# Six score visits a step instead of eight, and a new order of the engines around them

**Profile.** The page is one execution under the profiler, slowest core; times in us unless marked ns, Lnnn a source line. Parts: engine busy times, 40 slices in busy tenths (PEclk is TensorE's granted clock), DMA queues, the critical chain, the costliest instruction groups (busy, mean ns, idle before and its releaser), DMA issues.

```text
span 1418.0 us, 24008 instructions
## 1 busy us (share of the span) xinstructions
PE 1253.3 (88%) x7256; PEld 865.8 (61%) x7256; DVE 840.7 (59%) x2166; ACT 585.6 (41%) x1387; POOL 326.4 (23%) x487
## 2 busy tenths in 40 slices
PE   1588888888999999999999999999987729999995
PEld 0455555555666666666666666666655618888884
DVE  4465666666676766676666666656665633444443
ACT  1255555545555555545555555455542002111110
POOL 2211112111223323223232222212221630111111
PEclk7789999999999999999999999999997959999998
DMA  5311111111121212221211122112154962565630
GB/s 198 120 65 57 64 56 63 63 38 53 66 70 56 70 58 82 66 67 63 70 63 63 60 65 77 52 59 74 59 177 159 310 213 100 194 223 196 215 117 17
DMA packets 99118, 139.55 MB, mean 98 GB/s; under 512 B 9848, under 2 KB 71162, under 8 KB 98808
## 3 DMA queue, kind: packets, MB, share of 16 engines
q1 hardware_dynamic: 90504, 113.81, 24.5%
q10 hardware_dynamic: 4464, 16.25, 2.8%
q0 software_dynamic: 4096, 8.82, 1.6%
HBM read 94.76 MB, written 48.00 MB: 101 GB/s over the span
## 4 chain that ended last, share of the span: by engine, by line
PE 73%; issue 8%; DVE 7%; ACT 4%; DMA 3%; POOL 2%; SPq 1%; DVEq 0%; POOLq 0%; ACTq 0%
PE Z L668 17%; PE SC L650 15%; PE Z L814 8%; PE SC L788 8%; PE XA L693 6%; PE XA L622 5%; PE XB L622 4%; ACT E L849 4%; PE XA L632 4%; PE XB L632 4%; DVE vs L1032 2%; DVE V L1042 1%; DMA out<-th 1%; PE XB L677 1%; POOL slots_s L1412 1%
## 5 line engine op out<-in xcount | busy, mean ns | idle before, releaser
L849 ACT ACTIVATE E<-SC,nm 128x512 f32<-128x512 f32 (+7 forms) x512 | 376.4, 738 | 425.2 <-DVE nm L1054 423.6
L1054 DVE CUSTOM_DVE_ANT_0 SC<-SC,mask 128x512 f32<-128x512 f32 (+7 forms) x512 | 379.0, 780 | 279.7 <-PE SC L650 279.4
L650 PE MATMUL SC<-XQ,XK 64*128 64x512 f32 (+3 forms) x2304 | 286.0, 371 | 49.9 <-ACT E L849 45.9
L668 PE MATMUL Z<-E,vs 128*64 128x512 f32 (+3 forms) x1536 | 273.2, 498 | 22.4 <-DVE vs L1032 22.3
L650 PEld LDWEIGHTS SC<-XQ,XK 64*128 64x128 f32 x2304 | 187.7, 190 | 150.9 <-issue 136.4
L668 PEld LDWEIGHTS Z<-E,vs 128*64 128x64 f32 x1536 | 101.2, 138 | 163.4 <-issue 114.1
L814 PE MATMUL Z<-W,hh 128*128 128x256 f32 x512 | 114.9, 383 | 2.2 <-DVE yb L1275 2.2
L788 PE MATMUL SC<-bT,W 128*128 128x256 f32 x512 | 114.4, 383 | 0.0
L814 PEld LDWEIGHTS Z<-W,hh 128*128 128x128 f32 x512 | 97.4, 193 | 15.5 <-DVE yb L1275 2.6
L788 PEld LDWEIGHTS SC<-bT,W 128*128 128x128 f32 x512 | 98.5, 193 | 13.4
L849 ACT ACTIVATION_READ_ACCUMULATOR E<-SC,nm 128x1 f32 x512 | 99.5, 194 | 0.0
(11 more groups left out here) (193 smaller groups left out, 1718.6 us busy)
## 6 DMA issues: line engine op xcount, KB each, us to landing
W<-in_w SPq DMA_DIRECT2D x32, 1024.0 KB, 8.6
z_s<-zs ACTq DMA_DIRECT2D x31, 512.0 KB, 2.6
zt<-z_s SPq DMA_DIRECT2D x24, 512.0 KB, 3.8
W<-in_wqk SPq DMA_DIRECT2D x33, 257.0 KB, 2.8
slots_s<-zt SPq DMA_DIRECT2D x16, 520.0 KB, 4.0
xb<-slots_s SPq DMA_DIRECT2D x16, 520.0 KB, 3.8
xb<-xh_s SPq DMA_DIRECT2D x24, 256.0 KB, 4.5
Wv<-in_wv SPq DMA_DIRECT2D x17, 256.0 KB, 2.7
```

Source lines behind the costliest of these rows:

```text
L650: last = pe.matmul(SC[h][:, at:at + z - a], XK[rows, ap, kp, lo:lo + P], XQ[rows, ap, qp, a:z], start=(t == 0), stop=(t == 2))
L668: last = pe.matmul(Z[DH * h:DH * h + DH, a:z], vs[:, kb, DH * h:DH * h + DH], E[:, h, EOFF[kb] + a - lo:EOFF[kb] + z - lo], start=(kb == 0 ...
L849: act.activation(E[:, h, EOFF[kb]:EOFF[kb + 1]], SC[h][:, at:at + S - lo], ACT.Exp, bias=nm[:, h, kb:kb + 1], scale=-1.0, accum_out=rs[:, ...
L1054: dve.tensor_tensor_reduce(SC[h][:, at:at + S - lo], SC[h][:, at:at + S - lo], mask[:, 0:S - lo], 1.0, BIG, ALU.add, ALU.min, nm[:, h, kb: ...
```

**Old kernel.**

| | us |
|---|---|
| time, median of 3 (lowest, highest) | 1421.41 (1420.43, 1422.74) |
| the profiled execution: its time / its span | 1419.77 / 1418.0 |
| busy, of the span: TensorE | 1253.3 (88%) |
| VectorE | 840.7 (59%) |
| ScalarE | 585.6 (41%) |
| GpSimd | 326.4 (23%) |
| TensorE busy from 500 to 700 us, granted clock 1.00 | 193.83 of 200 |
| TensorE busy from 70 to 300 us, granted clock 0.92 | 199.96 of 230 |
| TensorE busy from 1010 us to the end | 342.26 of 408 |

**Reference program.**

```python
h = _layernorm(x) * (1 + ca) + sa
normed = h * rsqrt(mean(h * h) + EPS)
q, k, v = split(normed @ W_qkv.T + b_qkv)          # 16 heads of 64
scores = einsum('bhqd,bhkd->bhqk', q, k)
scores = where(causal_mask, -inf, scores)
attn = softmax(scores, axis=-2)
x = x + ga * (einsum('bhqk,bkhd->bqhd', attn, v) @ W_o.T + b_o)
h = _layernorm(x) * (1 + cb) + sb
x = x + gb * expert_layer(h)                       # gate, capacity 256, 16 experts, ReLU
```

**Modification.** Scores of blocks 4 and 5 are issued together, and so are those of 6 and 7: a step has six visits where it had eight. Their columns in PSUM and what they wait for stay. The q piece of a step is projected ahead of the late weighing and no longer behind it; both value pieces go into the last visit, and the second weighing sits behind the scores of 5. On ScalarE, the q piece's copy goes ahead of the copy of `Z`, and the layer norm's Square ahead of the copies of k and q. On VectorE, the layer norm's `xnb` goes ahead of `pt`, `xn2` ahead of reduction 3, reductions 4 and 5 follow each other, as do 6 and 7, and in every second step the late values are scaled ahead of the last value piece.

```diff
 PIECES = [
-    {0: [("q", 0)], 2: [("k", 0), ("q", 1)], 4: [("k", 1)], 6: [("v", 0)], 7: [("v", 1)]},
+    {0: [("q", 0)], 2: [("k", 0), ("q", 1)], 4: [("k", 1)], 5: [("v", 0), ("v", 1)]},
...
+VISITS = [(0,), (1,), (2,), (3,), (4, 5), (6, 7)]
+COLUMN = [0, P, 2 * P, 3 * P, 0, 5 * P, 2 * P, 7 * P]
...
-WEIGH_AT = {3: 0, 5: 1}
-SCALE_AT = {2: 0, 4: 1}
+WEIGH_IN = {3: 0, 4: 1}
...
# TensorE
-                for kb in range(TPB):
+                for v, visit in enumerate(VISITS):
                     if st.has("att"):
-                        score(kb)
-                    if st.has("late") and kb == 0:
+                        for kb in visit:
+                            score(kb)
+                    if st.has("post") and v == 5:
+                        bank = aux("b")
+                        for c in range(NC):
+                            last = pe.matmul(bank[:, 0:NE], h2T[:, c, :], wg[:, c, :], ...)
+                        last.then_inc(auxb_full, 1)
+                    if st.has("proj"):
+                        for piece in PIECES[pp].get(v, ()):
+                            project(*piece)
+                    if st.has("late") and v == 0:
                         weigh(LATE)
-                    if st.has("att") and kb in WEIGH_AT:
-                        weigh(WEIGH_AT[kb])
-                    if st.has("post") and kb == 1:
+                    if st.has("post") and v == 1:
...
-                    if st.has("post") and kb == 5:
+                    if st.has("post") and v == 4:
                         transpose_tile(h2[:, pp, :], "b", "h2")
...
+                    if st.has("att") and v in WEIGH_IN:
+                        weigh(WEIGH_IN[v])
+                    if st.has("ln") and v == 5:
                         transpose_tile(hn, "a", "hn")
# ScalarE, the order of a step
+                for v, visit in enumerate(VISITS):
+                    if st.has("post") and v == 5:
+                        ... h2T <- XB
+                    if st.has("att"):
+                        for kb in visit:
+                            exponentials(kb)
+                    if st.has("ln") and v == 2:
+                        ... Square of ha
+                    for kind, half in PIECES[pp].get(v, ()) if st.has("proj") else ():
+                        if kind != "v":
+                            take(kind, half)
+                    if st.has("late") and v == 0:
...
# VectorE, the order of a step (conditions left out)
+    reduce(0); stats(xln); reduce(1); take_low("q", 0); xnb; pt
+    reduce(2); stats(x1); scale_values(0); xn2
+    reduce(3); take_low("k", 0); take_low("q", 1); lms; scale_values(1)
+    reduce(4); reduce(5); hn; take_low("k", 1)
+    reduce(6); reduce(7); logits; take_values(first)
+    scale_values(LATE) if pp == 0; take_values(second); scale_values(LATE) if pp == 1; hTl
-    reduce(0); stats(xln); reduce(1); take_low("q", 0); pt; xnb
-    reduce(2); stats(x1); scale_values(0)
-    reduce(3); take_low("k", 0); take_low("q", 1); xn2
-    reduce(4); lms; scale_values(1); reduce(5); take_low("k", 1)
-    reduce(6); hn; logits; reduce(7); take_values(first)
-    take_values(second); scale_values(LATE); hTl
```

More of the change, by code:

```diff
@@ L102 @@
 PIECES = [
-    {0: [("q", 0)], 2: [("k", 0), ("q", 1)], 4: [("k", 1)], 6: [("v", 0)], 7: [("v", 1)]},
-    {0: [("q", 0)], 2: [("k", 0), ("q", 1)], 4: [("k", 1)], 6: [("v", 2)], 7: [("v", 3)]},
-]
+    {0: [("q", 0)], 2: [("k", 0), ("q", 1)], 4: [("k", 1)], 5: [("v", 0), ("v", 1)]},
+    {0: [("q", 0)], 2: [("k", 0), ("q", 1)], 4: [("k", 1)], 5: [("v", 2), ("v", 3)]},
+]
+VISITS = [(0,), (1,), (2,), (3,), (4, 5), (6, 7)]
+COLUMN = [0, P, 2 * P, 3 * P, 0, 5 * P, 2 * P, 7 * P]
 SETS = [(0, 1), (2, 3), (4, 5, 6, 7)]
-WEIGH_AT = {3: 0, 5: 1}
-SCALE_AT = {2: 0, 4: 1}
+WEIGH_IN = {3: 0, 4: 1}
 LATE = 2
@@ L645, in score @@
                     for n, (a, z) in enumerate(spans):
-                        at = a if kb < 4 else a - HALF + (kb % 2) * HALF
+                        at = COLUMN[kb] + a - lo
                         for t, (kp, qp) in enumerate(((0, 0), (0, 1), (1, 0))):
@@ L678, in transpose_tile @@
                     last.then_inc(auxa_full if which == "a" else auxb_full, 1)
-                for kb in range(TPB):
+                for v, visit in enumerate(VISITS):
                     if st.has("att"):
-                        score(kb)
-                    if st.has("late") and kb == 0:
+                        for kb in visit:
[3 more added lines that the diff above has]
+                        for c in range(NC):
+                            last = pe.matmul(bank[:, 0:NE], h2T[:, c, :], wg[:, c, :], start=(c == 0), stop=(c == NC - 1))
+                        last.then_inc(auxb_full, 1)
[3 more added lines that the diff above has]
+                    if st.has("late") and v == 0:
                         weigh(LATE)
-                    if st.has("att") and kb in WEIGH_AT:
-                        weigh(WEIGH_AT[kb])
-                    if st.has("post") and kb == 1:
+                    if st.has("post") and v == 1:
                         if isinstance(st.b, int) and st.b == 1:
@@ L694, in step @@
                         last.then_inc(auxa_full, 1)
-                    if st.has("proj"):
-                        for piece in PIECES[pp].get(kb, ()):
-                            project(*piece)
-                    if st.has("post") and kb == 5:
+                    if st.has("post") and v == 4:
                         transpose_tile(h2[:, pp, :], "b", "h2")
[L700 to L705, removed]
+                    if st.has("att") and v in WEIGH_IN:
+                        weigh(WEIGH_IN[v])
+                    if st.has("ln") and v == 5:
                         transpose_tile(hn, "a", "hn")
@@ L839, in step, with exponentials @@
                 pp, ap = st.pp, st.att_par
-                for kb in range(TPB):
-                    if st.has("att"):
[L842 to L852, removed]
+                def exponentials(kb):
+                    lo = kb * P
+                    at = COLUMN[kb]
+                    for h in range(2):
+                        if h == 0:
+                            act.wait_ge(s["pv"], st.of("pv", st.has("late") if kb in SETS[LATE] else 0))
+                        act.wait_ge(negmax_done[h], st.of("negmax", kb + 1))
+                        act.activation(E[:, h, EOFF[kb]:EOFF[kb + 1]], SC[h][:, at:at + S - lo], ACT.Exp,
+                                       bias=nm[:, h, kb:kb + 1], scale=-1.0,
+                                       accum_out=rs[:, kb, h:h + 1]).then_inc(exp_done[h], 1)
@@ new lines, in take @@
+                def take(kind, half):
+                    which, use = piece_use(st, (kind, half))
+                    bank, full, at_ = ((XB, auxb_full, st.of("auxb", use)) if which == "b" else
+                                       (XA, auxa_full, st.of("auxa", use)))
+                    act.wait_ge(full, at_)
+                    if kind == "q" and half == 0:
+                        act.wait_ge(s["wsplit"], st.of("wsplit", 1))
+                    x, k = (XQ, 0) if kind == "q" else (XK, 1)
+                    act.activation(x[:, pp, 0, half * HALF:(half + 1) * HALF], bank[:, :], ACT.Identity,
+                                   bias=qkb[:, pp, k:k + 1], scale=-1.0 if k else 1.0).then_inc(s["hi"], 1)
@@ new lines, in step @@
+                for v, visit in enumerate(VISITS):
+                    if st.has("post") and v == 5:
+                        act.wait_ge(auxb_full, st.of("auxb", turn_use(st)))
+                        act.activation(h2T[:, :, :], XB[:, 0:D].rearrange("p (c t) -> p c t", c=NC), ACT.Copy).then_inc(auxb_free, 1)
+                    if st.has("att"):
+                        for kb in visit:
+                            exponentials(kb)
+                    if st.has("ln") and v == 2:
+                        act.wait_ge(s["h"], st.of("h", 1))
+                        act.activation(xnb[:, :], ha[:, :], ACT.Square, accum_out=lss[:, :]).then_inc(s["ss"], 1)
+                    for kind, half in PIECES[pp].get(v, ()) if st.has("proj") else ():
+                        if kind != "v":
+                            take(kind, half)
+                    if st.has("late") and v == 0:
@@ L1044, in take_values @@
                                       bvB[:, bass.ds(st.j * CV, CV)].unsqueeze(1).broadcast_to([P, 2, CV]), ALU.add).then_inc(free, 1)
[L1046 to L1087, removed]
-                            dve.tensor_scalar(lms[:, :], lss[:, :], 1.0 / D, RMS_EPS, ALU.mult, ALU.add).then_inc(s["ms"], 1)
-                        if kb == 6:
-                            dve.wait_ge(s["rr"], st.of("rr", 1))
-                            dve.wait_ge(auxa_full, st.n("auxa"))
-                            dve.tensor_scalar(hn[:, :], ha[:, :], lrr[:, :], None, ALU.mult).then_inc(s["hn"], 1)
-                    if st.has("post"):
-                        if kb == 2:
```

(105 more changed lines are left out.)

**Effect.** Change in run time: -1.6%.

The changed kernel takes 1399.5 us (median of 4 runs, 1395.31 to 1402.89) where the kernel before takes 1421.64; the ratio is 0.984, with a 95% interval of 0.981 to 0.988. It is 22 us faster. The profiled execution took 1402.89 us with a span of 1401.1 us, 16.9 us under the span before (1418.0).

What follows compares the result with a forecast made beforehand. TensorE was taken to bound the attention steps, busy about 97% with every part running. Terms summed to 21 to 27 us off; with part back as waits, 19 us was taken: 1402 us, range 1389 to 1417.

Steps and rivals of the forecast that it cites:

- Joining visits saves a fixed part of each: TensorE score visits: fixed part 0.41 us, 0.06 hidden; two fewer visits save 0.5 to 0.7 us a step, 16 to 22 us.
- Filling the wait for the late values is worth 0: Step start: filling the 0.79 us wait gains 0, since block 1's scores need block 0's second exponential.
- The q piece waits for the bank beside it: Every second step start: q piece waits for the subtraction emptying its neighbour bank, about 0.15 us, 2 us in all.
- The wait ahead of the first weighing: Layer norm's subtraction ahead of output projection's addition: 0.33 us wait before first weighing mostly goes, 7 us over 23 steps.
- Something comes back: Whole kernel: of the 21 to 27 us sum, part should return as waits, so 19 us off is taken.
- The strongest other side: VectorE's reductions 4 and 5 delay scores 6 and 7 some 1.3 us a step: loss about 20 us, 1440; slower 0.11.

**Why the prediction was right.**

The forecast was 1402 us (1389 to 1417), and 1399.5 was measured. The main cause is the one named, joining the score visits: 22.0 us less from the scores of 4 to the next step, over 31 steps. But one step of the reasoning was incomplete, and one term was twice too large; that the total came out so close is in part luck, told below.

**Joining visits saves a fixed part of each: right in size, wrong as a sufficient cause.** The forecast was 0.5 to 0.7 us a step from joining; the stretch from the scores of 4 to the next step lost 0.71. With the visits split again and the rest of the change kept, the kernel took 1423.7 us (8.2 us of them lie from the scores of 6 to the next step, beyond the time before, in part as waits that this mix adds). But with the visits joined and nothing else changed it took 1422.9 us: the prediction credited the joined visits alone and did not ask what then comes sooner. It was the second weighing, for which the values were not yet scaled (0.16 us), and the last value piece, whose bank still held the logits (0.40 us). With the scaling ahead of reduction 4 and the gate's product ahead of the value pieces, joining gave 1400.2 us. Main cause, then: joined visits plus these two moves, 19.1 of the 22.0 us by the traces, 0.62 us a step. The other 2.9 us, for which the forecast had no term, lie where the changed kernel has the h2 transpose right behind the k piece.

**What the fixed part is.** The steps without an output projection show it. The kernel before in one of them, start and duration:

```profile
85.45 0.62 PE L650 MATMUL SC<-XQ,XK 64*128 64x256 f32 x6
86.00 0.39 PE L632 MATMUL XA<-Wvh,hTh 128*128 128x256 f32 x1
...
87.39 0.28 PE L632 MATMUL XA<-Wvh,hTl 128*128 128x256 f32 x1
87.60 0.55 PE L650 MATMUL SC<-XQ,XK 64*128 64x128 f32 x6
88.08 0.39 PE L632 MATMUL XB<-Wvh,hTh 128*128 128x256 f32 x1
88.30 0.28 PE L632 MATMUL XB<-Wvl,hTh 128*128 128x256 f32 x1
```

and the changed kernel:

```profile
88.14 0.91 PE L653 MATMUL SC<-XQ,XK 64*128 64x256 f32 x12
88.98 0.39 PE L635 MATMUL XA<-Wvh,hTh 128*128 128x256 f32 x1
...
90.37 0.28 PE L635 MATMUL XA<-Wvh,hTl 128*128 128x256 f32 x1
90.49 0.28 PE L635 MATMUL XB<-Wvh,hTh 128*128 128x256 f32 x1
90.60 0.28 PE L635 MATMUL XB<-Wvl,hTh 128*128 128x256 f32 x1
```

Before, the stretch from the scores of 6 to the next step has visits 6 and 7 at 0.55 and 0.48 us, 0.21 us from the last product of one value piece to the scores of 7 (0.12 between the products of a piece), and 0.22 us behind the first product of the next. Joined they are one visit of 0.84 us, and the two value pieces follow each other at 0.12. That is 0.19, 0.09 and 0.10 us: 0.38 of the 0.40 saved. So in this stretch only half of the saving is in the visits themselves, where the forecast had put all of it. The loss sits where the shape of the tile changes: scores use 64x128 tiles, weighing 128x64, all else 128x128. A step with all parts had 18 such changes and has 14. The Trainium skill, TensorEngine Tiling (Array Packing), Key Properties, says that changing the tiling mode, not just the tile, drains TensorE; these gaps agree with it, and so does the 0.14 us a step by which the changed kernel, with the transpose next to the k piece, is shorter from 4 to 6 than the joined kernel with the two waits taken away. A check from the split kernel: there the transpose has moved too, but the stretch from 4 to 6 keeps its 5 changes of shape, and it keeps its 6.10 us. No run changed the shapes alone, so that the shape is the reason is argued and not shown.

**Filling the wait for the late values is worth 0: right, but for 0.5 us.** The forecast was that the stretch from the first scores to those of block 1 keeps its length, since those wait for block 0's exponentials. At every second step it stayed at 5.70 us. With the q piece alone put back behind the late weighing, its copy on ScalarE included, 10.6 us of waits returned and the kernel took 1390.7 us, not more than the changed one (1.8 of the 8.8 us between them is this stretch; 4.8 us of the traces' difference lie where the clock falls). Only in three steps without a layer norm did the filled wait shorten the stretch, from 6.79 to 6.62 us.

**The q piece waits for the bank beside it: right.** Forecast 0.15 us at every second step, 2 us; measured 0.18 us at each such step with all parts, 1.8 us over all steps. But this stretch grew by 3.9 us. The other 2.1 us are also there in each run with joined visits and the old place of the q piece (192.1 to 192.2 us against 190.1): in most of the long steps the first scores now come 0.11 us behind the start of VectorE's copy of the last value piece, where they came 0.34 us behind it, and VectorE's work from there on, with the 1.73 us scaling, is no shorter. Part of the gain is a wait moved across the step's border.

**The wait ahead of the first weighing: right in cause, mis-sized.** Forecast: 0.33 us in 23 steps, 7 us, from VectorE doing the layer norm's subtraction ahead of the output projection's addition. The cause was confirmed: with the addition first again, and nothing else changed back, the kernel took 1402.7 us and the wait of 0.32 us came back. But it was there in 7 steps only, every second one of the 14 that have both `ln` and `post`, at 0.49 us each: 3.4 us. One timeline was read as if it stood for all steps.

**Something comes back: right in amount, not shown as waits throughout.** The forecast of 19 us off left 2 to 8 us of its sum for this. The start of the step gave back 2.1 us beyond the 1.8 us of the q piece, and the profiled execution 3.9 us more at the lower clock, which is not shown to come from the change. Here lies the luck: the term for the first weighing was 3 to 4 us too large, the stretch with the transpose brought 2.9 us that had no term, and the two nearly cancel.

**The strongest other side did not occur.** It was that the exponentials of 5 come too late for the scores of 6 and 7. In a step of the changed kernel they end 1.2 us ahead of them (ScalarE's last, from 623.61, is through at 624.28, the scores go at 625.50), as forecast:

```profile
623.61 0.59 ACT L853 ACTIVATE E<-SC,nm 128x384 f32<-128x384 f32 x1
624.07 0.21 ACT L853 ACTIVATION_READ_ACCUMULATOR E<-SC,nm 128x1 f32 x1
```

**What to carry to other kernels.**

Where a full TensorE changes between kinds of matmul, count the changes: here each one taken out went with about 0.2 us (0.38 us for two, in the rows above), and no list of waits shows it, only the starts of successive instructions. When work is pulled together, ask at once what now comes sooner and whether its operands and its bank are ready; the join alone brought nothing, and with two small moves 21 us. A wait that ends before another chain does is hardly worth filling, and a term must be multiplied by the steps in which the trace shows it, not by all that have the instruction.

**What was not expected of the hardware.**

The same scaling of 128x512 values took 0.69 us at one step's end and 1.73 us at the next, where GpSimd computed on the value weights meanwhile (from 599.30, 1.28 us). In the changed kernel:

```profile
599.30 1.28 POOL L1347 TENSOR_TENSOR Wvl<-Wv,Wvh 128x512 fp32r<-128x512 f32 x1
599.41 1.73 DVE L1043 TENSOR_TENSOR vs<-V,ri 128x512 f32<-128x512 f32 x1
...
629.45 0.69 DVE L1043 TENSOR_TENSOR vs<-V,ri 128x512 f32<-128x512 f32 x1
```

It is so in all 32 scalings of late values: 16 overlap the GpSimd work by 1.0 to 1.2 us and take 1.55 to 1.73 us, and the 16 that do not take 0.69. The 1 us is most of what makes every second step's start the long one (6.9 against 5.7 us). No run moved the GpSimd work, so that it is the cause is read from the traces alone. And runs of one program differed by 7.6 us with the granted clock of the whole run (0.940 to 0.945), where TensorE has an idle stretch of 3.6 us in each of nine steps.
